# Last pair's down products inside the first FFN chunk, chunk 0's rows normalised in the last search, sixteen score steps ahead of the attention loop

## The chip, the cores and the metric

One NeuronCore of one Trainium2 chip runs the whole program. The metric is the device time of the program in microseconds (us), median of the runs shown. Five engines work beside each other, each through its own list in order: TensorE (PE in the profile, its weight loads PEld), VectorE (DVE), ScalarE (ACT), GpSimd (POOL) and SyncE (SP, which here only issues transfers). They wait for each other by semaphores. PE writes into PSUM, eight banks of 128 x 512 float32.

## The reference

Four layers act in a row on 1024 rows of 512 numbers (2 batches of 512 tokens), each as x = x + layer(layernorm(x)).

```python
# 1: gated layer with pruning, I = 1376
s = silu(x @ w_gate.T)
s[the k = I // 2 entries of a row with the smallest |s|] = 0
y = (s * (x @ w_up.T)) @ w_down.T
# 2 and 4: FFN with 4-bit codes, I = 1792, groups of 128 rows
w = (codes - zeros) * scales
y = (silu(x @ gate) * (x @ up)) @ down
# 3: attention, 32 heads of 16
y = softmax(q @ k.T / 4) @ v @ ow + ob
```

## The kernel before, in words

The 1024 rows are eight **tiles** of 128 rows; two tiles are a **pair**, four are a **chunk** (`CHUNKS` = 2). A product of float32 precision is made of three float16 products (`mm3`, lines 1439 to 1441: high x high, high x low, low x high), so every operand is split into a high part (ACT copies it to float16) and a low part (DVE or POOL subtracts).

**Layer 1** goes pair by pair. Gate and up products of a pair; then a search for the threshold that keeps half of each row: `count` on ACT (line 667, sums of signs against a guess) and `step` on DVE (lines 936 and 939, the next guess) alternate, six looks a pair; `mask`, `largest`, `finish`, `verify` and `prune` on DVE then find the threshold exactly and zero the small entries. The pruned rows are turned by PE (`turn`, line 1448, 11 transposes a tile), split by ACT and DVE (`fill_h`, lines 651 and 901), and multiplied with the down weights (`pair_down`, 33 products a tile); DVE adds the result to x (`down_added`, line 1094). The down products of a pair run under the search of the next one. The search of the last pair (tiles 6 and 7) has no next pair: it is spread over the first chunk of layer 2, one piece behind each block (`last_pair`), and its products run behind that chunk.

**Layers 2 and 4**, the FFNs, go by chunks: `ffn_chunk(f, c)` is FFN f on chunk c, and there are four calls: (0,0), (0,1), (1,0), (1,1). A chunk has 14 **blocks** of 128 middle columns (`FB`). In a block PE makes 8 groups of 2 products (line 1590), in the order gate 0, up 2 of the block before, gate 1, up 3 of the block before, up 0, gate 2, up 1, gate 3, through banks 4 to 7, and between them the 12 down products of the block two before (`down`). Gate 0 and up 0 go to ACT (line 756), the six others are scaled and added by DVE (lines 1180 and 1191), and DVE also multiplies gate with up (line 1197), ACT does silu and the high part (761, 765), POOL the low part (542). Down products gather in banks 0 to 3 over the chunk; `last_down` (1628, 1632) ends it. A bank can be written again only after its reader is done: that is how PE, two or three groups ahead, is held to DVE's pace. In FFN 0, POOL also decodes the down codes, one piece a block.

Before a chunk its rows are normalised: statistics and reciprocal root on DVE (`ln_stats`, `ln_variance`, `better_root` three times, or all at once in `ln_rstd`), the rows themselves (`ln_normed`, 1079), 16 transposes on PE (`turn_rows`, 1537), the high part on ACT (`norm`, 750), the low part on DVE (`ln_low`, 1088). For chunks (0,1) to (1,1) this is laid into the blocks of the chunk ahead where the rows are ready. In chunk (0,1) they are not: its tiles 6 and 7 are those of the last pair.

The end of a chunk in FFN 0 is added to x by DVE from banks 0 to 3 (`ffn_added`, 1219). In FFN 1 ACT copies the banks out and POOL adds them (`row_out`, `add_rows`, `row_sum`), in the first two blocks of the chunk behind.

**Layer 3.** 12 units of query, key and value products for each batch. The scores are computed twice: once to get each row's maximum (PE `scores`, 1725, two of 48 rows of the array a step; DVE `maxes`, 1340), and again turned, with the maximum taken off, for the exponentials (PE `scores_t`, 1738; ACT `exps`, 818; PE `weigh`, 1752). 128 steps; the first kind is `AHEAD` = 12 steps ahead of the second. The first 12 steps of maxima run between the 8 query and key units of batch 1, whose results DVE takes out of PSUM (`qkv_evict`, 1319). Behind the loop DVE divides by the sums (`divide`, 1387), in an order fixed by transfers on SP's queue (`move_context`), and adds the projected rows (`projected`, 1351).

All this is an order written out by hand; nothing plans it. The functions of each engine stand in one block: `sync`, `gpsimd`, `scalar`, `vector`, `tensor`.

## Time and profile before

| | us |
|---|---|
| median of 3 runs | 846.89 (845.48 to 847.25) |
| the profiled execution | 848.42 |
| its span in the trace | 846.6 |
| PE busy | 797.0 (94%) |
| DVE busy | 691.9 (82%) |
| ACT busy | 429.9 (51%) |
| POOL busy | 440.7 (52%) |
| chain that ended last | PE 59%, DVE 24%, ACT 6%, issue 4%, POOL 4% |

The span runs from the first to the last instruction in the trace; the execution's time has 1.8 us more around it. Stages by the trace: layer 1 to 178, chunk (0,0) from 186 to 283, the last pair's products and the rows of the next chunk to 307, chunk (0,1) to 399, attention to 663, chunks (1,0) and (1,1) to the end. A busy share says little here, since PE is nearly always busy; what counts is where PE stands idle or at its lower clock, and what ended that.

### The profile page before, as it was taken

The page shows a single profiled execution, that of the slowest core. Times are in us where ns is not written, and L with a number is a line of the kernel's source. Part 1 is how long each engine was busy: PE and PEld are TensorE (multiplying, and loading weights), DVE is VectorE, ACT ScalarE, POOL GpSimd, SP SyncE. Part 2 cuts the span into 40 slices and gives each one's busy share as a digit, 9 for nine tenths or more (in the row PEclk, how much of TensorE's full clock was granted, in tenths as well). Part 3 has the DMA queues.
Part 4 walks back from the last instruction along what each step waited for, and adds up shares of the span by engine and source line. Part 5 has one row for each costly group of instructions (what it writes and reads, how often), then busy time and mean ns, then how long its engine had stood idle before and what let it go on. Part 6 is the DMA issues. An engine that isn't in the chain of part 4 may idle for free.

```text
span 846.6 us, 11812 instructions
## 1 busy us (share of the span) xinstructions
PE 797.0 (94%) x4073; PEld 330.1 (39%) x4073; DVE 691.9 (82%) x1201; ACT 429.9 (51%) x588; POOL 440.7 (52%) x648
## 2 busy tenths in 40 slices
PE   8999999988899969999999999998999899999997
PEld 4545554543334524444533211111123344444443
DVE  7786746759999768898857799998998789878875
ACT  6786556465334224443302488885873544444442
POOL 0387877965676207766664948944802221223211
PEclk9999999999999989999999999998999999999999
DMA  9755543331222050000170103214533000000001
GB/s 366 228 150 153 159 144 107 107 105 38 57 58 55 1 223 1 1 1 1 38 112 2 36 17 64 61 30 52 47 27 29 0 1 1 1 26 26 1 1 50
DMA packets 49337, 54.54 MB, mean 64 GB/s; under 512 B 11660, under 2 KB 40316, under 8 KB 49276
## 3 DMA queue, kind: packets, MB, share of 16 engines
q1 hardware_dynamic: 41980, 47.86, 20.7%
q0 software_dynamic: 7296, 5.91, 4.2%
q8 instruction: 32, 0.52, 0.3%
q14 instruction: 29, 0.24, 0.1%
HBM read 41.02 MB, written 2.10 MB: 51 GB/s over the span
## 4 chain that ended last, share of the span: by engine, by line
PE 59%; DVE 24%; ACT 6%; issue 4%; POOL 4%; DMA 2%; SPq 0%; DVEq 0%; ACTq 0%
PE ps L1590 16%; DVE work L1340 13%; PE ps L1439 12%; PE ps L1441 11%; PE ps L1440 11%; ACT work L667 3%; PE ps L1752 3%; DMA x<-in_x 2%; PE ps L1725 2%; DVE wa L1180 2%; DVE wa L1191 2%; POOL work L542 1%; POOL wa L563 1%; PE ps L1537 1%; DVE work L948 1%
## 5 line engine op out<-in xcount | busy, mean ns | idle before, releaser
L1590 PE MATMUL ps<-work,wf 128*128 128x512 f16 x896 | 233.2, 384 | 11.2 <-ACT wa L756 3.8
L542 POOL TENSOR_TENSOR work<-work 128x512 f16<-128x512 f32 x56 | 64.9, 1159 | 218.0 <-ACT work L765 218.0
L1340 DVE TENSOR_REDUCE work<-ps 128x1 f16<-128x512 f32 x256 | 159.4, 682 | 11.0 <-PE ps L1725 10.7
L818 ACT ACTIVATE wa<-ps 128x1024 f32<-128x1024 f32 x128 | 126.6, 1025 | 50.9 <-PE ps L1738 50.9
L1180 DVE SCALAR_TENSOR_TENSOR wa<-ps,work,wa 128x512 f32<-128x512 f32 x168 | 125.1, 745 | 23.0 <-PE ps L1590 15.8
L1191 DVE SCALAR_TENSOR_TENSOR wa<-ps,work,wa 128x512 f32<-128x512 f32 x168 | 125.3, 746 | 14.2 <-PE ps L1590 7.7
L1590 PEld LDWEIGHTS ps<-work,wf 128*128 128x128 f16 x896 | 85.6, 99 | 126.4 <-ACT wa L756 8.6
L756 ACT ACTIVATE wa<-ps,work 128x512 f32<-128x512 f32 x112 | 76.1, 679 | 99.5 <-PE ps L1590 99.5
L1439 PE MATMUL ps<-wa,work 128*128 128x512 f16 (+1 forms) x328 | 120.8, 368 | 3.7 <-DVE work L1051 2.0
L1441 PE MATMUL ps<-wa,work 128*128 128x512 f16 (+1 forms) x328 | 120.8, 368 | 0.0
L1440 PE MATMUL ps<-wa,work 128*128 128x512 f16 (+1 forms) x328 | 120.7, 368 | 0.0
L1439 PE MATMUL ps<-wf,work 128*128 128x512 f16 x208 | 79.0, 380 | 6.0 <-POOL work L542 5.3
L1725 PE MATMUL ps<-work 48*128 48x512 f16 x224 | 70.5, 390 | 10.9 <-DVE work L1340 8.2
L1441 PE MATMUL ps<-wf,work 128*128 128x512 f16 x208 | 78.8, 379 | 0.0
L1440 PE MATMUL ps<-wf,work 128*128 128x512 f16 x208 | 78.8, 379 | 0.0
L761 ACT ACTIVATE work<-wa 128x512 f32<-128x512 f32 x56 | 35.3, 630 | 79.9 <-DVE wa L1180 79.8
L667 ACT ACTIVATE work<-work,cur 128x1376 f16<-128x1376 f32 x48 | 68.8, 1435 | 6.3 <-DVE cur L939 3.3
L515 POOL TENSOR_TENSOR work<-work 128x256 int32<-128x256 int32 x56 | 48.7, 869 | 43.1 <-DMA work<-in_gate_w 36.6
L1738 PE MATMUL ps<-work 49*128 49x512 f16 x224 | 58.3, 387 | 0.5 <-ACT wa L818 0.5
L1725 PEld LDWEIGHTS ps<-work 48*128 48x128 f16 x224 | 16.5, 93 | 99.1 <-DVE work L1340 88.8
L765 ACT ACTIVATE work<-work 128x512 f16<-128x512 f32 x56 | 35.3, 630 | 29.8 <-DVE work L1197 27.8
L1439 PEld LDWEIGHTS ps<-wa,work 128*128 128x128 f16 x328 | 32.2, 98 | 39.3 <-DVE work L1051 2.4
(153 smaller groups left out, 1193.5 us busy)
## 6 DMA issues: line engine op xcount, KB each, us to landing
work<-in_gate_z SPq DMA_DIRECT2D x28, 128.0 KB, 2.9
work<-in_gate_w SPq DMA_DIRECT2D x28, 128.0 KB, 3.1
work<-in_up_z SPq DMA_DIRECT2D x28, 128.0 KB, 2.9
work<-in_up_w SPq DMA_DIRECT2D x28, 128.0 KB, 3.0
work<-in_down_z SPq DMA_DIRECT2D x28, 128.0 KB, 3.0
work<-in_down_w SPq DMA_DIRECT2D x28, 128.0 KB, 2.2
work<-in_down_s SPq DMA_DIRECT2D x28, 128.0 KB, 2.9
work<-in_qkvw SPq DMA_DIRECT2D x1, 3072.0 KB, 10.1
```

The costliest lines, as they stand in the source:

```text
L542: pool.tensor_tensor(h_t[b][1], h_f[b], h_t[b][0], ALU.subtract).then_inc(hf_lo, 1)
L667: act.activation(scratch16[:, j, :], v_abs[n % 2][:, j, :], ACT.Sign, scale=-1.0, bias=cur[:, j:j + 1], accum_out=signs[:, j:j + 1]).then_ ...
L756: act.activation((gate_sum, up_sum)[k][b], ps[:, 4, :], ACT.Copy, scale=(gate_scale, up_scale)[k](0, ib)).then_inc(act_evicted, 1)
L818: act.activation(probs[kb % PB][:, t % 2, :, :], ps[:, 3 + t % 2 * 2:5 + t % 2 * 2, :], ACT.Exp, scale=HD ** -0.5).then_inc(exp_done, 1)
L1180: dve.scalar_tensor_tensor(gate_sum[n % 2], ps[:, (6, 5, 7)[g - 1], :], gate_scale(g, n), gate_sum[n % 2], ALU.mult, ALU.add).then_inc(dve ...
L1191: dve.scalar_tensor_tensor(up_sum[n % 2], ps[:, (6, 5, 7)[g - 1], :], up_scale(g, n), up_sum[n % 2], ALU.mult, ALU.add).then_inc(dve_evict ...
L1340: dve.tensor_reduce(maxima[:, p % 2, at:at + 1], ps[:, r % 3, :], AX, ALU.max).then_inc(max_done, 1)
L1439: pe.matmul(dst, st[0], mv[0], start=first, stop=False)
L1440: pe.matmul(dst, st[0], mv[1], start=False, stop=False)
L1441: return pe.matmul(dst, st[1], mv[0], start=False, stop=last)
L1590: mm = pe.matmul(ps[:, bank, :], w[:, g, ib * P:(ib + 1) * P], x_in[part][:, g, :], start=part == 0, stop=part == 1)
L1725: pe.matmul(ps[:, r % 3, :], stack_of(0, slot, 1)[rows, 0, qt * P:(qt + 1) * P], stack_of(1, slot, 1)[rows, 0, :], start=True, stop=True). ...
```

## The change

1. **Rows of chunk 0.** DVE's `ln_normed(0)` stands behind the first step of the last search instead of behind the fourth; PE turns all four tiles ahead of the second row's down products; DVE's `ln_low(0)` and the step `LOOKS - 2` stand ahead of the chunk. ACT's `count` for that step stands ahead of the chunk too, and the last count is cut into two halves, behind blocks 0 and 1.
2. **Last pair.** Behind block 9 (`BREAK`) of chunk (0,0) all engines do the last pair's turns, splits and down products; block 8's down products are moved into that place, and block 10 has none. Both tiles gather in bank 7 (`DO`). DVE does statistics and root of tiles 4 to 6 there, of tile 7 in blocks 10 to 12, and normalises in blocks 11 to 13. PE turns the rows at the end of the chunk. The stretch between chunks (0,0) and (0,1) is gone.
3. **Chunk (0,0)'s result** is copied out by ACT and added by POOL in the first blocks of chunk (0,1).
4. **Attention.** `AHEAD` is 16: each half of a query or key unit has one whole step of scores behind it, and ACT, not DVE, takes the 8 units of batch 1 out of PSUM (`Identity` with scale and bias).

```diff
-    AHEAD = 12
+    AHEAD = 16
+    BREAK = 9
-        row_sum = [work[:, at + j * H:at + (j + 1) * H] for j in range(CH)]
+        row_sum = [xn] + 2 * [[work[:, at + j * H:at + (j + 1) * H] for j in range(CH)]]
...
-        EARLY = ((0,), (1, 2), (3,), (4, 5), (6,), (7, 8), (9,), (10, 11))
-
         def early(n, half):
-            parts = [(t, j) for t in EARLY[n] for j in range(2)]
-            at = len(parts) // 2
-            return parts[at:] if half else parts[:at]
+            return [(2 * n + half, j) for j in range(2)]
...
             def attn_parts(n):
+                if n < 2:
+                    add_rows(0, ((0, 1), (2, 3))[n])
...
             norm(0, x_t[0])
-            ffn_chunk(0, 0, lambda n: count(PAIRS - 1, LOOKS - 2 + n) if n < 2 else None)
-            for j in range(2):
-                for g in range(GB):
-                    fill_h(g, (4, 6, 5)[g])
+            count(PAIRS - 1, LOOKS - 2)
+
+            def last_pair(n):
+                if n < 2:
+                    count(PAIRS - 1, LOOKS - 1, (n,))
+                if n == BREAK:
+                    for j in range(2):
+                        for g in range(GB):
+                            fill_h(g, (4, 6, 5)[g])
+
+            ffn_chunk(0, 0, last_pair)
...
+            act.wait_ge(bias_loaded, 16)
             for n in range(8):
+                i = QK_ORDER[n]
+                act.wait_ge(qkv_mm, UNITS + n + 1)
...
+                act.activation(qk_full[n % 2], ps[:, unit_bank(1, n), :], ACT.Identity, scale=1.0 / WS,
+                               bias=bias_qk[:, i:i + 1]).then_inc(qkv_out, 1)
                 qk_high(1, n)
...
                 if n + 1 < PAIRS:
                     fill_x(t + 3)
+                else:
+                    ln_normed(0, range(CH))
...
                 else:
-                    ln_normed(0, range(CH))
+                    ln_low(0, x_t)
                     down_added(t - 1, DO)
+                    step(n, LOOKS - 2)
...
-                if n == 9:
-                    ln_stats(sel, 1, range(2))
...
+                if n == BREAK:
+                    for g in range(GB):
+                        fill_h(g, (4, 6, 5)[g])
+                    for g in range(GB):
+                        if g == GB - 1:
+                            down_added(TILES - 2, DO)
+                        fill_h(g, (4, 6, 5)[g])
+                    dve.wait_ge(da_added, TILES - 1)
+                    ln_stats(sel, 1, range(3))
+                    ln_rstd(sel, 0, 3)
+                    down_added(TILES - 1, DO)
+                if n == BREAK + 1:
+                    dve.wait_ge(da_added, TILES)
+                    ln_stats(sel, 1, range(3, 4))
+                    ln_variance(sel, 3, 4)
+                if BREAK + 1 <= n < BREAK + 1 + NEWTON:
+                    better_root(sel, 3, 4)
+                if n > BREAK + 1 and n < FB:
+                    ln_normed(1, {11: (0,), 12: (1,), 13: (2, 3)}[n])
...
                     def first_rows(g):
-                        if g == GB - 1:
+                        if g == 0:
                             pe.wait_ge(ua_used, TILES)
-                            turn_rows(0, range(2))
-                        if g == GB:
-                            turn_rows(0, range(2, CH))
+                            turn_rows(0)
...
+                            if between is not None and n == BREAK + 1 and late == "U3":
+                                pe.wait_ge(da_added, TILES)
                             for_dve(n, late)
-                        if n >= 2:
+                        if n >= 2 and (between is None or n != BREAK + 1):
                             down(n - 2, k)
...
+            def last_pair_down(down):
+                pe.wait_ge(pruned, TILES - 1)
+                pe.wait_ge(act_evicted, 2 * (BREAK + 1))
+                turn(PAIRS - 1, 0, 0, 4)
+                for j in range(2):
+                    down(BREAK - 1, j)
+                pe.wait_ge(dve_evicted, dve_turn(BREAK, "U1") + 1)
+                turn(PAIRS - 1, 0, 1, 6)
+                turn(PAIRS - 1, 0, 2, 5)
+                pe.wait_ge(dve_evicted, dve_turn(BREAK, "G3") + 1)
+
+                def second_row(g):
+                    if g == 0:
+                        for j in range(2, CH):
+                            down(BREAK - 1, j)
+                        pe.wait_ge(da_added, TILES - 1)
+
+                pair_down(PAIRS - 1, (4, 6, 5), DO, DO, "h", second_row)
```

How the lists of the engines move at three places. **PE, end of the last search.** L1439 to L1441 are down products, L1448 turns pruned rows, L1537 turns the four tiles of chunk 0. Before:

```order
L1441 MATMUL ps<-wa,work 128x512
L1537 MATMUL ps<-ident,work 128x128 x8
L1439 MATMUL ps<-wa,work 128x512
L1440 MATMUL ps<-wa,work 128x512
L1441 MATMUL ps<-wa,work 128x512
L1439 MATMUL ps<-wa,work 128x512
L1440 MATMUL ps<-wa,work 128x512
L1441 MATMUL ps<-wa,work 128x512
L1439 MATMUL ps<-wa,work 128x512
L1440 MATMUL ps<-wa,work 128x512
L1441 MATMUL ps<-wa,work 128x512
L1537 MATMUL ps<-ident,work 128x128 x8
```

With the change (line numbers are nine higher):

```order
L1450 MATMUL ps<-wa,work 128x512
L1457 MATMUL ps<-ident,work 128x128 x3
L1546 MATMUL ps<-ident,work 128x128 x16
L1448 MATMUL ps<-wa,work 128x512
L1449 MATMUL ps<-wa,work 128x512
L1450 MATMUL ps<-wa,work 128x512
```

The 16 transposes of rows, eight behind two thirds of the second tile's products and eight at their end, now stand together ahead of all of them.

**DVE, behind block 9 of chunk (0,0).** L1180 and L1191 are the additions of a block, L1197 its product. Before:

```order
L1180 SCALAR_TENSOR_TENSOR wa<-ps,work,wa 128x512
L1057 BN_STATS stats<-x 128x6 x2
L1191 SCALAR_TENSOR_TENSOR wa<-ps,work,wa 128x512
L1180 SCALAR_TENSOR_TENSOR wa<-ps,work,wa 128x512
L1191 SCALAR_TENSOR_TENSOR wa<-ps,work,wa 128x512
L1197 SCALAR_TENSOR_TENSOR work<-wa,work 128x512
L1180 SCALAR_TENSOR_TENSOR wa<-ps,work,wa 128x512
```

With the change (L1206, L1217, L1223 are the additions and the product, L924 the low parts, L1117 the down results):

```order
L1206 SCALAR_TENSOR_TENSOR wa<-ps,work,wa 128x512
L924 TENSOR_TENSOR work<-ps,work 128x512 x2
L924 TENSOR_TENSOR work<-ps,work 128x384
L924 TENSOR_TENSOR work<-ps,work 128x512 x2
L1117 SCALAR_TENSOR_TENSOR x<-ps,x 128x512
L924 TENSOR_TENSOR work<-ps,work 128x384
L1080 BN_STATS stats<-x 128x6 x3
L1092 MEMSET newton 128x3
```

Where two statistics stood, there are now six splits, the addition of tile 6 and three statistics with a whole root; the addition of tile 7 stands behind that root and ahead of block 10.

**DVE, query and key units of batch 1.** L1340 is a maximum, L1319 takes a unit out of PSUM. Before:

```order
L1340 TENSOR_REDUCE work<-ps 128x1 x3
L1319 TENSOR_SCALAR work<-ps,bias_qk 128x512
L1340 TENSOR_REDUCE work<-ps 128x1 x3
L1319 TENSOR_SCALAR work<-ps,bias_qk 128x512
L1340 TENSOR_REDUCE work<-ps 128x1 x3
L1345 STREAM_TRANSPOSE work<-work 128x32
```

With the change:

```order
L1377 MEMSET work 128x15
L1351 TENSOR_REDUCE work<-ps 128x1 x16
L1356 STREAM_TRANSPOSE work<-work 128x32
L1351 TENSOR_REDUCE work<-ps 128x1 x16
```

The units' copies are gone from DVE's list, and 32 maxima stand there instead of 24.

## Rows read from the trace of the kernel before

**Rows 1.** The page, part 1: busy time of each engine, share of the span.

```profile
PE 797.0 (94%) x4073; PEld 330.1 (39%) x4073; DVE 691.9 (82%) x1201; ACT 429.9 (51%) x588; POOL 440.7 (52%) x648
```

**Rows 2.** Timeline of PE, last search: start, us, instruction, count, idle before.

```profile
172.94 0.38 PE L1439 MATMUL ps<-wa,work 128*128 128x512 f16 x1
...
179.18 1.43 PE L1537 MATMUL ps<-ident,work 128*128 128x128 f32 x8 [0.90 <-DVE work L1079]
...
185.78 1.02 PE L1590 MATMUL ps<-work,wf 128*128 128x512 f16 x4 [2.35 <-issue]
...
197.13 0.39 PE L1439 MATMUL ps<-wf,work 128*128 128x512 f16 x1 [0.63 <-POOL work L542]
```

**Rows 3.** Timeline of DVE in the same stretch.

```profile
170.07 0.16 DVE L936 SCALAR_TENSOR_TENSOR frac<-signs,sums 128x2 f32<-128x2 f32 x1 [3.03 <-ACT work L667]
...
178.21 3.10 DVE L1079 TENSOR_SCALAR work<-x,mean_var,rstd 128x512 f32<-128x512 f32 x4
```

**Rows 4.** Timeline of ACT at the start of the first chunk.

```profile
179.91 1.34 ACT L750 ACTIVATE work<-ps 128x512 f16<-128x512 f32 x2 [2.21 <-PE ps L1537]
...
188.81 1.43 ACT L667 ACTIVATE work<-work,cur 128x1376 f16<-128x1376 f32 x1
```

**Rows 5.** Timeline of PE, last pair's products to the second chunk.

```profile
282.98 0.38 PE L1439 MATMUL ps<-wa,work 128*128 128x512 f16 x1
...
285.36 0.38 PE L1441 MATMUL ps<-wa,work 128*128 128x512 f16 x1
...
304.09 1.12 PE L1537 MATMUL ps<-ident,work 128*128 128x128 f32 x4 [4.19 <-DVE work L1079]
306.62 6.37 PE L1590 MATMUL ps<-work,wf 128*128 128x512 f16 x20 [1.42 <-DVE work L1088]
...
317.88 0.38 PE L1439 MATMUL ps<-wf,work 128*128 128x512 f16 x1 [0.67 <-issue]
```

**Rows 6.** Timeline of PE, the same boundary in the second FFN.

```profile
752.48 1.03 PE L1590 MATMUL ps<-work,wf 128*128 128x512 f16 x4
...
762.60 0.38 PE L1439 MATMUL ps<-wf,work 128*128 128x512 f16 x1 [0.72 <-POOL work L542]
```

**Rows 7.** Windows: us, busy (instructions) of PE, PEld, DVE, ACT, POOL, granted clock, DMA.

```profile
186.00:190.00 4.00, 3.65 (x11) 1.23 (x10) 1.57 (x3) 2.46 (x3) 0.00 (x0) 0.64 0.19 37
224.00:228.00 4.00, 2.98 (x14) 1.19 (x13) 3.83 (x15) 1.73 (x3) 2.62 (x5) 1.00 0.21 67
304.00:308.00 4.00, 2.49 (x8) 1.15 (x8) 1.33 (x3) 0.90 (x2) 0.00 (x0) 0.50 1.02 425
```

**Rows 8.** Timeline of DVE in later blocks of the first chunk.

```profile
251.82 1.27 DVE L1057 BATCH_NORM_STATS2 stats<-x 128x6 f32<-128x512 f32 x2
...
265.11 0.75 DVE L1191 SCALAR_TENSOR_TENSOR wa<-ps,work,wa 128x512 f32<-128x512 f32 x1
...
269.88 0.71 DVE L863 SCALAR_TENSOR_TENSOR newton<-rstd 128x2 f32<-128x2 f32 x1
...
271.10 0.75 DVE L1191 SCALAR_TENSOR_TENSOR wa<-ps,work,wa 128x512 f32<-128x512 f32 x1
```

**Rows 9.** Timeline of PE, query and key products with scores between.

```profile
435.64 0.39 PE L1725 MATMUL ps<-work 48*128 48x512 f16 x1
435.96 0.39 PE L1439 MATMUL ps<-work,wa 128*128 128x512 f16 x1
...
437.36 0.39 PE L1725 MATMUL ps<-work 48*128 48x512 f16 x2
437.68 0.39 PE L1439 MATMUL ps<-work,wa 128*128 128x512 f16 x1
```

**Rows 10.** Timeline of DVE, last maxima and the end of the attention.

```profile
608.77 7.46 DVE L1340 TENSOR_REDUCE work<-ps 128x1 f16<-128x512 f32 x12 [0.22 <-PE ps L1725]
...
637.06 3.35 DVE L1387 RECIPROCAL work<-work 128x512 f32<-128x512 f32 x1 [1.04 <-DMA work<-work]
...
649.61 0.69 DVE L1351 SCALAR_TENSOR_TENSOR x<-ps,x 128x512 f32<-128x512 f32 x1 [1.47 <-PE ps L1441]
```

125 lines of the change are left out of this document (45 added, 80 removed).

## The prediction

> **What bounds the kernel now.** The page's first part says that PE is busy for 94% of the span [rows 1], so the whole time follows PE, and the question is only where PE stands still or runs slowly. I read the chain of waits first: through layer 1 and the FFNs it runs over PE's products or DVE's additions, in the attention loop over DVE's maxima. Then I read the timeline of PE at the two places that the change opens, and of DVE for what each block costs it.
>
> A product of 512 columns starts every (285.36 - 282.98) / 11 = 0.216 us when nothing holds it [rows 5]. At the end of the last search PE stands for 0.90 us for the normalised rows, and for 2.35 us ahead of the first FFN group, when the rows have to come back from ACT and DVE [rows 2]. Between chunks (0,0) and (0,1) the stretch from the last pair's first product to the next chunk takes 306.62 - 282.98 = 23.6 us, with 4.19 and 1.42 us of it idle behind the last tile's rows [rows 5]. Both gaps have a second price: behind them the granted clock is 0.64 and 0.50 of full, where 0.50 is the lower of the two levels, 1.2 GHz, and products take twice as long [rows 7]. The same boundary in the second FFN, where nothing lies between the chunks, shows what is left when both are gone: 762.60 - 752.48 = 10.1 us from the first group to the first down product [rows 6], against 197.13 - 185.78 = 11.35 in chunk (0,0) [rows 2] and 317.88 - 306.62 = 11.26 in chunk (0,1) [rows 5].
>
> **1. Rows of chunk 0 in the last search.** DVE's four normalisations took 3.10 us and now start where DVE waited 3.03 us for ACT's counts [rows 3]; they hide there, late by 0.1 at most. PE's list from 172.94 on is the second tile's 33 products (7.1 us) and 16 transposes (1.75 us at 0.11 each, near the 1.43 us that eight of them show with a late one among them [rows 2]). Nothing of it now waits, so PE is through at 172.9 + 8.9 = 181.8 and starts the chunk there, not at 185.8: 4.0 us gained. What takes the wait's place: ACT does the four high parts (1.34 us for two [rows 4]) from about 177.7 on and then the pair of counts, 2.9 us at 1.43 each [rows 4], so its first eviction comes at about 183.05, some 0.55 us behind what PE would allow, and the last count's second half still delays one silu by about 0.25. I charge 0.8. The clock no longer falls: 11.35 becomes 10.1, a gain of 1.2. Sum -4.4. Bounds: the 0.90 and 2.35 of idle time less the 0.8 give -2.4 if the clock falls all the same; without the charge it is -5.2.
>
> **2. The break.** Removed: 23.6 us. Added inside the chunk: 66 products (14.2) and 22 transposes (2.4), less the 11 transposes that stood in the chunk's end before (1.2), plus 16 row transposes there now (1.7): 17.1 us. Stalls come on top. The first is block 8's down products, which now come 1 us sooner after their block and need POOL's low part; waits of that kind are 0.63 us now [rows 2], and I charge 0.5 more. In the rest of the break the pieces cover each other: the first turned piece needs ACT and DVE for some 1.4 us and has six down products (1.3) and seven transposes (0.8) behind it; the addition of tile 6, which frees bank 7, has 0.3 of transposes and six down products (1.3) behind it.
>
> The second stall is the large one. A DVE block is six additions and a product. With a root step it took 271.10 - 265.11 = 6.0 us, the root step being 271.10 - 269.88 = 1.2 of it, so 4.8 without [rows 8]. PE needs 28 products, 6.03 us. Block 10 now has only 16 products on PE, 3.45 us, but on DVE 4.8 + 0.65 for a statistic (two took 1.27 [rows 8]) + 0.8 for the variance's four small operations + 1.2 = 7.5. Blocks 11 and 12 have 4.8 + 1.2 + 0.6 = 6.6 each, block 13 has 5.8. DVE 26.5 against PE 3.45 + 3 x 6.03 = 21.5: PE is held for 5.0 us, less about 0.9 by which it may run ahead through the banks, so 4.1. DVE's splits, statistics of tiles 4 to 6 and root inside the break (some 10 us) lie under PE's 14.2 us of products and cost nothing; without that cover each would count in full.
>
> So the chunk's end moves by 17.1 + 0.5 + 4.1 = 21.7, and the 23.6 is gone: -1.9. The norms of chunk 1 lie under `last_down` as in the second FFN, where the next group follows at once [rows 6]. Bounds: with no DVE debt -6.0; with none of PE's lead and the first piece's and both bank waits bare (1.4 + 1.0 + 1.0) it is +2.4.
>
> **3. Results added by ACT and POOL.** DVE loses four additions (2.5 us), which lay ahead of the chunk under PE's work: nothing by itself. ACT's four copies and POOL's four additions are what the second FFN's boundary already has, and its first blocks are the 10.1 us above [rows 6]. With PE kept busy up to the boundary, the low clock goes: 11.26 to 10.1, -1.1 (0 to -1.4). The attention weights' transfer now waits for SP's last code transfer in block 12 or 13, which is still before the old start.
>
> **4. Attention.** One score alone costs 435.96 - 435.64 = 0.32 us until the next product starts, and two together cost 437.68 - 437.36 = 0.32 as well [rows 9], since the two use different rows of the array. So sixteen steps ahead in place of twelve are free for PE. DVE has 4 maxima a unit (2.5) in place of 3 and a copy (2.6); ACT, idle there, copies. In the loop a step costs DVE (7.46 + 0.22) / 6 = 1.28 us [rows 10], and four steps fewer are 5.1 us. They come back at the end, where 16 instead of 12 steps of exponentials run without maxima. A step there costs ACT about 1.0, so 4.1 us return and 1.0 stays. DVE's divisions cannot use the rest: the third already waits 1.04 us for a transfer, and the last projected row for PE by 1.47 [rows 10]. I take -0.9; bounds -1.5 (each step PE's 0.8) and +0.2 (1.3 us each, the spacing of exponentials in the present tail).
>
> **Sum:** -4.4 - 1.9 - 1.1 - 0.9 = -8.3 us. Against the profiled execution that is 848.4 to 840.1; that one lies 1.5 above the median of 846.9, so on the median's scale I predict **838.6 us**.
>
> **Rivals.**
> *A, the break is bare* (0.20). The pieces don't cover each other: the first split, the wait of block 8's products and the two waits for bank 7 count in full, 3.4 us, and PE has no lead, 0.9. For it: each turned piece goes through PE, ACT, DVE and PE, and the bank is single. Against it: the list has other products behind each. 838.6 + 4.3 = 842.9.
> *B, DVE catches up* (0.13). The debt of 4.1 vanishes, because PE's waits in the break let DVE start block 10 early. Against it: the addition of tile 7 stands ahead of block 10 on DVE, so DVE cannot start it before PE is through. 838.6 - 4.1 = 834.5.
> *C, the attention gives nothing* (0.06). The tail runs at 1.3 us a step: 839.7.
> *D, the clock falls after the break* (0.04, the slower side). Place: blocks 10 to 14 of chunk (0,0), where PE stands again and again for half a microsecond or one for DVE's banks. If the level drops and stays down for their 112 products, each costs 0.216 more: +24 us, 862.8. It decides from about 39 products at the lower level (8.3 / 0.216). Against it: in the window 224 to 228 PE stood for a whole microsecond within 4 and was granted 1.00 [rows 7]; the falls seen follow 2.35 and 4.19 us. The Trainium skill (TensorE: Matmul & The Clock Gate, A second HAM failure mode: psum-queue depth-cycling) tells of a kernel whose short idle times between groups, while it went round the PSUM banks, were enough to make the clock swing between its levels. By that rule the result would be D's, by the row it is the forecast; the window speaks for the row, hence the small chance.
> *E, no effect* (0.02): the gained time is given back in the attention's start or by POOL in blocks 2 to 5 of chunk (0,1), where it already holds PE a little.
>
> **How the numbers follow.** The forecast has 0.55. The range is 834.0 to 843.4. The range takes in B's 834.5 and A's 842.9, with half a microsecond beyond each for the spread of the runs shown, and so holds C too; outside are D, E and what the bounds of several steps would give together. 0.2% is 1.7 us, about what a measurement of this kernel can tell from no change. Forecast, A, B and C are faster by more: 0.94. E is within: 0.02. D is slower: 0.04.
>
> **What the new profile would show.** Step 1: the 16 transposes start near 173, the first group near 182, PE's granted clock is 1.00 from there on, and the first down product comes near 192.8. Step 2: no idle time above 1.1 us on PE between 246 and 266; then waits for DVE in blocks 10 to 13 that sum to about 4 us; chunk (0,1) starts near 300.6. Step 3: its first down product 10.1 us later. Step 4: the stretch of query and key units is as long as before, the loop's steps 1.28 us each, the tail 4 us longer, and the second FFN starts 8.3 us earlier than now, near 654.6. The forecast is wrong if the boundary between the chunks keeps a wait above 1 us, if the blocks behind the break cost more than 8 us of waiting, or if the granted clock anywhere between 182 and 400 is below 0.95.

## The result, and the profile after

The changed kernel took 837.73 us (median of 4 runs, 837.19 to 839.01), against 847.07 (median of 4, 845.48 to 848.79) for the kernel before: a ratio of 0.9895 with a 95% interval of 0.9878 to 0.9911, so 9.3 us less. The profiled execution took 837.19 us with a span of 835.4 us; that of before took 848.42. So the two traces stand 11.2 us apart, 1.9 more than the medians.

Every row below is of the changed kernel. Its line numbers are others: L1448 to L1450 are the three products of `mm3`, L1457 the turns of pruned rows, L1546 those of normalised rows, L1597 the FFN groups, L1637 `last_down`, L1206 and L1217 DVE's additions, L1102 its normalisation, L1117 `down_added`, L761 ACT's evictions, L545 POOL's low part; the kernels of the experiments differ from these by a few lines more. First the page, part 1, which answers to [rows 1]: PE has 4.8 us less of busy time with as many products, the first sign that low clock went.

```profile
PE 792.2 (95%) x4073; PEld 328.6 (39%) x4073; DVE 682.3 (82%) x1176; ACT 436.2 (52%) x600; POOL 446.1 (53%) x652
```

The timeline of PE from the last search to the first down product, against [rows 2]:

```profile
171.80 1.91 PE L1546 MATMUL ps<-ident,work 128*128 128x128 f32 x16
...
180.67 1.03 PE L1597 MATMUL ps<-work,wf 128*128 128x512 f16 x4
182.59 3.81 PE L1597 MATMUL ps<-work,wf 128*128 128x512 f16 x16 [0.89 <-ACT wa L761]
187.03 2.55 PE L1597 MATMUL ps<-work,wf 128*128 128x512 f16 x10 [0.63 <-ACT wa L761]
190.01 0.60 PE L1597 MATMUL ps<-work,wf 128*128 128x512 f16 x2 [0.43 <-DVE wa L1206]
191.25 0.39 PE L1448 MATMUL ps<-wf,work 128*128 128x512 f16 x1 [0.63 <-POOL work L545]
```

The 16 transposes and 33 products run without a wait, 8.87 us from the first transpose to the first group. The waits of 0.89 and 0.63 us are ACT, which is late because the pair of counts stands ahead of its first eviction; before, the same two were 0.35 and 0.48, so 0.69 more now. The stretch ends at 191.25 instead of 197.13, 5.88 us earlier. But 1.15 us of that was there before the change begins: the last turned piece ahead of these rows started at 172.62 before and at 171.47 now, though nothing ahead of it had changed. The two traces part in layer 1: before, PE waited 2.01 us for DVE at 63.9 and the granted clock fell to 0.56 and 0.59 in the two windows behind it (64 to 68 us); in the changed kernel's trace it waited 1.49 us there and the clock stayed at 1.00. The trace of the first experiment, made from the kernel before, shows no fall there either, and that of the run with more work on DVE, made from the changed kernel, shows one (behind 2.48 us). So this is a difference of executions, not of kernels. So the part itself gave 4.73.

The timeline of PE through the break, the blocks behind it and the next chunk, against [rows 5]:

```profile
244.46 0.60 PE L1457 MATMUL ps<-ident,work 128*128 128x128 f32 x4
245.96 0.39 PE L1448 MATMUL ps<-wf,work 128*128 128x512 f16 x1 [0.90 <-POOL work L545]
...
264.77 4.38 PE L1597 MATMUL ps<-work,wf 128*128 128x512 f16 x18
...
269.59 0.61 PE L1597 MATMUL ps<-work,wf 128*128 128x512 f16 x2 [0.43 <-DVE wa L1206]
270.82 0.39 PE L1448 MATMUL ps<-wf,work 128*128 128x512 f16 x1 [0.63 <-POOL work L545]
274.09 0.61 PE L1597 MATMUL ps<-work,wf 128*128 128x512 f16 x2 [0.50 <-DVE wa L1217]
278.11 0.39 PE L1448 MATMUL ps<-wf,work 128*128 128x512 f16 x1 [0.40 <-POOL work L545]
...
299.16 0.38 PE L1637 MATMUL ps<-wf,work 128*128 128x512 f16 x1
299.55 1.04 PE L1597 MATMUL ps<-work,wf 128*128 128x512 f16 x4
...
309.63 0.38 PE L1448 MATMUL ps<-wf,work 128*128 128x512 f16 x1 [0.67 <-issue]
```

From 246 to 264.8 PE doesn't stand once. Behind it come eight waits that the timeline names, 3.3 us in all. Between the last product of one chunk (299.16) and the first of the next (299.55) nothing is left of the 4.19 and 1.42 us. The windows show the clock of the same stretch, where [rows 7] had 0.64 and 0.50 (granted clock, in parts of full speed: the figure behind the five busy times):

```profile
182.00:186.00 4.00, 3.41 (x15) 1.33 (x16) 3.70 (x7) 2.87 (x5) 3.57 (x6) 1.00 0.51 120
266.00:300.00 34.00, 30.61 (x143) 12.96 (x142) 31.16 (x54) 12.18 (x21) 17.55 (x25) 1.00 0.47 163
300.00:304.00 4.00, 3.65 (x17) 1.28 (x15) 2.74 (x5) 2.35 (x4) 2.44 (x2) 1.00 0.00 0
```

The timeline of DVE from the break on, the first additions of blocks 10 to 13 and two that follow them, against [rows 8]:

```profile
248.53 1.16 DVE L924 TENSOR_TENSOR work<-ps,work 128x512 f16<-128x512 f32 x2 [1.95 <-ACT work L656]
...
265.40 0.69 DVE L1117 SCALAR_TENSOR_TENSOR x<-ps,x 128x512 f32<-128x512 f32 x1 [3.24 <-PE ps L1450]
266.00 0.74 DVE L1217 SCALAR_TENSOR_TENSOR wa<-ps,work,wa 128x512 f32<-128x512 f32 x1
...
273.28 0.75 DVE L1217 SCALAR_TENSOR_TENSOR wa<-ps,work,wa 128x512 f32<-128x512 f32 x1
...
279.27 1.05 DVE L1102 TENSOR_SCALAR work<-x,mean_var,rstd 128x512 f32<-128x512 f32 x1
280.25 0.74 DVE L1217 SCALAR_TENSOR_TENSOR wa<-ps,work,wa 128x512 f32<-128x512 f32 x1
...
287.19 0.74 DVE L1217 SCALAR_TENSOR_TENSOR wa<-ps,work,wa 128x512 f32<-128x512 f32 x1
...
293.38 1.59 DVE L1217 SCALAR_TENSOR_TENSOR wa<-ps,work,wa 128x512 f32<-128x512 f32 x2
```

DVE works without a pause from 265.40 to 296: blocks of 7.3, 7.0, 6.9 and 6.2 us, 27.4 in all. It stands 3.24 us ahead of tile 7's addition, and starts block 10 only behind it.

The attention, against [rows 9] and [rows 10]. The turns of eight maxima (STREAM_TRANSPOSE) are its clock: one comes every eight steps.

```profile
555.12 0.21 DVE L1356 STREAM_TRANSPOSE work<-work 128x32 f16<-128x32 f16 x1
...
565.32 0.21 DVE L1356 STREAM_TRANSPOSE work<-work 128x32 f16<-128x32 f16 x1
...
580.15 0.21 DVE L1356 STREAM_TRANSPOSE work<-work 128x32 f16<-128x32 f16 x1
...
610.76 0.21 DVE L1356 STREAM_TRANSPOSE work<-work 128x32 f16<-128x32 f16 x1
...
626.91 3.35 DVE L1396 RECIPROCAL work<-work 128x512 f32<-128x512 f32 x1 [6.20 <-DMA work<-work]
```

Eight steps take 10.20 us here (565.32 - 555.12), and 10.30 before. The eight steps that end at 580.15 take 14.83 and have four reciprocals in them; I come back to them. Behind the last turn (610.76) DVE's third large reciprocal waits 6.20 us for a transfer, where it waited 1.04 before. From DVE's last clearing ahead of the first maximum (424.23) to its first addition in the second FFN (653.13) the attention takes 228.90 us instead of 231.85; below, every time of the attention is this one.

Stage by stage the two traces differ by 1.15 (layer 1, unchanged), 4.73 (rows of chunk 0), 1.19 (break), 1.18 (ramp of chunk (0,1)) and 2.95 (attention), 11.2 in all. Without the first, 10.05 are the change's; the attention's part is one that varies between executions, as the experiments show. The medians give 9.3; the runs of either kernel scatter by more than the 0.8 that is left.

### The profile page after: what moved, and what is told of

It reads as the page before. It is cut to its first block, busy times and chain, and to the rows that moved or that the text cites. A ratio compares the mean times of both kernels' runs of the same rounds, so it can differ in the third digit from the quotient of the medians.

```text
span 835.4 us, 11806 instructions
## 1 busy us (share of the span) xinstructions
PE 792.2 (95%) x4073; PEld 328.6 (39%) x4073; DVE 682.3 (82%) x1176; ACT 436.2 (52%) x600; POOL 446.1 (53%) x652
## 4 chain that ended last, share of the span: by engine, by line
PE 56%; DVE 24%; ACT 6%; issue 6%; POOL 4%; DMA 2%; SPq 0%; DVEq 0%; ACTq 0%
PE ps L1597 14%; DVE work L1351 12%; PE ps L1448 11%; PE ps L1450 11%; PE ps L1449 11%; ACT work L672 3%; PE ps L1765 3%; DVE wa L1206 2%; PE ps L1738 2%; DMA x<-in_x 2%; DVE wa L1217 2%; POOL work L545 1%; POOL wa L572 1%; DVE work L971 1%; PE ps L1457 1%
## 5 line engine op out<-in xcount | busy, mean ns | idle before, releaser
L1597 PE MATMUL ps<-work,wf 128*128 128x512 f16 x896 | 230.8, 380 | 9.5 <-ACT wa L761 4.5
L545 POOL TENSOR_TENSOR work<-work 128x512 f16<-128x512 f32 x56 | 64.8, 1158 | 200.5 <-ACT work L770 200.5
L1206 DVE SCALAR_TENSOR_TENSOR wa<-ps,work,wa 128x512 f32<-128x512 f32 x168 | 125.2, 745 | 19.9 <-PE ps L1597 12.4
L1217 DVE SCALAR_TENSOR_TENSOR wa<-ps,work,wa 128x512 f32<-128x512 f32 x168 | 125.3, 746 | 14.2 <-PE ps L1597 7.8
L1597 PEld LDWEIGHTS ps<-work,wf 128*128 128x128 f16 x896 | 84.0, 98 | 124.8 <-DVE wa L1217 10.1
L761 ACT ACTIVATE wa<-ps,work 128x512 f32<-128x512 f32 x112 | 76.1, 679 | 103.5 <-PE ps L1597 103.5
L1448 PE MATMUL ps<-wa,work 128*128 128x512 f16 (+1 forms) x328 | 120.2, 367 | 3.3 <-DVE work L1074 1.5
L1450 PE MATMUL ps<-wa,work 128*128 128x512 f16 (+1 forms) x328 | 120.1, 366 | 0.0
L1448 PE MATMUL ps<-wf,work 128*128 128x512 f16 x208 | 79.1, 380 | 8.5 <-POOL work L545 7.9
L1450 PE MATMUL ps<-wf,work 128*128 128x512 f16 x208 | 78.9, 379 | 0.0
L518 POOL TENSOR_TENSOR work<-work 128x256 int32<-128x256 int32 x56 | 46.5, 830 | 42.1 <-DMA work<-in_gate_w 35.4
L1448 PEld LDWEIGHTS ps<-wa,work 128*128 128x128 f16 x328 | 32.0, 98 | 38.8 <-DVE work L1339 2.2
```

The source lines that it names most:

```text
L545: pool.tensor_tensor(h_t[b][1], h_f[b], h_t[b][0], ALU.subtract).then_inc(hf_lo, 1)
L761: act.activation((gate_sum, up_sum)[k][b], ps[:, 4, :], ACT.Copy, scale=(gate_scale, up_scale)[k](0, ib)).then_inc(act_evicted, 1)
L1206: dve.scalar_tensor_tensor(gate_sum[n % 2], ps[:, (6, 5, 7)[g - 1], :], gate_scale(g, n), gate_sum[n % 2], ALU.mult, ALU.add).then_inc(dve ...
L1217: dve.scalar_tensor_tensor(up_sum[n % 2], ps[:, (6, 5, 7)[g - 1], :], up_scale(g, n), up_sum[n % 2], ALU.mult, ALU.add).then_inc(dve_evict ...
L1448: pe.matmul(dst, st[0], mv[0], start=first, stop=False)
L1450: return pe.matmul(dst, st[1], mv[0], start=False, stop=last)
```

## The experiments

Medians are of 4 to 12 runs. The kernel before had medians of 846.2 to 847.1 in the batches in which they were made, so a difference of less than about 1 us from the changed kernel's 837.73, which was measured in one batch only, says little by itself. A stretch that is told in hundredths is from the profiled execution, one of each kernel. Most stretches repeat there to 0.1 us, in kernels that share them. The attention doesn't: with 12 steps ahead in the old form it took 231.85, 231.89 and 231.32 us in three kernels, and with 16 ahead and the same loop 228.90, 228.54, 228.92, 229.57 and 230.05 in five. What varies is the 16 steps around the four reciprocals, where the clock falls: 26.04 to 26.58 us with 12 ahead, 24.99 to 26.19 with 16. The windows of the changed kernel there, and then of the kernel of the sixth experiment, whose loop is the same:

```profile
574.00:576.00 2.00, 1.85 (x11) 0.33 (x11) 1.88 (x4) 0.78 (x1) 1.56 (x4) 0.53 0.37 53
576.00:578.00 2.00, 2.00 (x14) 0.29 (x7) 0.38 (x1) 0.35 (x2) 2.00 (x5) 0.61 0.91 84
```

```profile
574.00:576.00 2.00, 2.00 (x11) 0.20 (x8) 1.48 (x3) 1.02 (x1) 1.97 (x5) 0.50 0.48 58
576.00:578.00 2.00, 2.00 (x13) 0.32 (x12) 0.79 (x2) 0.35 (x1) 2.00 (x5) 0.50 0.88 76
578.00:580.00 2.00, 2.00 (x13) 0.29 (x14) 1.10 (x2) 0.67 (x1) 2.00 (x5) 0.60 0.65 118
```

Behind the same waits (0.90, 1.02 and 1.02 us) the clock is low in two windows of the first and in four of the second (572 to 574 has 0.70).

**Rows of chunk 0 alone**, on the kernel before.

```diff
+                else:
+                    ln_normed(0, range(CH))
...
-                        if g == GB - 1:
+                        if g == 0:
                             pe.wait_ge(ua_used, TILES)
-                            turn_rows(0, range(2))
-                        if g == GB:
-                            turn_rows(0, range(2, CH))
+                            turn_rows(0)
...
-            ffn_chunk(0, 0, lambda n: count(PAIRS - 1, LOOKS - 2 + n) if n < 2 else None)
+            count(PAIRS - 1, LOOKS - 2)
+            ffn_chunk(0, 0, lambda n: count(PAIRS - 1, LOOKS - 1, (n,)) if n < 2 else None)
```

> The kernel before with part 1 alone (rows of chunk 0 normalised behind the first step of the last search, their transposes ahead of the second row's products, two halves of the last count behind blocks 0 and 1). Theory: the prediction's term of 4.4 us; the new kernel's trace shows 4.7 between the last turned piece and the first down product, and nothing behind it gives any back, so 847.1 - 4.7 = 842.4 us, with the first group 8.9 us behind the start of the transposes and the clock at 1.00 behind it. Rival: in blocks 0 to 8 of the first chunk DVE's search holds PE (blocks of 6.4 to 7.8 us where PE's 28 products need 6.05), so that the chunk follows DVE and an earlier start of PE is lost again; then the last pair's products start at the old time and the kernel stays above 846.

Measured: 841.47 us (840.39 to 842.69), ratio 0.9937 (0.9920 to 0.9954), 5.4 us less than before (846.92 in that batch). In its trace DVE's products of blocks 0 to 12 keep their distances of before to 0.02 us but one, which is 0.23 shorter. So the rival falls: the chunk is held by DVE block for block, yet DVE itself starts it earlier, and all of the gain arrives.

**The maxima 12 steps ahead again**, on the changed kernel; ACT keeps the units.

```diff
-    AHEAD = 16
+    AHEAD = 12
+        EARLY = ((0,), (1, 2), (3,), (4, 5), (6,), (7, 8), (9,), (10, 11))
```

> The new kernel with the maxima 12 steps ahead again, in the old pattern; ACT still takes the units of batch 1 out of PSUM. The traces give the attention 2.9 us less in the new kernel than before: 4 loop steps and a longer tail (1.0 by the prediction), 10.20 in place of 10.30 us for eight steps (1.3 over the loop), and a shorter stretch of low clock around the four reciprocals (1.3). Theory: all three hang on where the maxima stand against the other steps, so 837.7 + 2.9 = 840.6 us, the eight steps at 10.30 again. Rival 1, the prediction as written: 838.6. Rival 2: the gain comes from ACT taking over the units' copies: 837.7, unchanged.

Measured: 838.94 us (838.31 to 840.46), ratio 0.9910 (0.9893 to 0.9926), 1.2 above the changed kernel. By the median this is rival 1, and 1.7 us short of the theory. The trace gives more: the attention takes 231.55 us, 2.65 more than in the changed kernel's trace. Two parts of that repeat in every trace: the way to the third turn is 4.95 us longer and the tail behind the last turn 4.60 shorter, 0.35 together, and eight steps take 10.30 us again. The third, the 16 steps around the reciprocals (26.23 us, against 25.03 in the changed kernel), is the one that varies, so that the distance of the maxima sets its length is not shown. Rival 2 falls: ACT's taking the units is worth 0.3 (the way to the third turn is 53.89 us in place of 54.22).

**Rows of tiles 4 to 6 normalised inside the break**, on the changed kernel.

```diff
                     ln_rstd(sel, 0, 3)
+                    ln_normed(1, range(3))
                     down_added(TILES - 1, DO)
...
-                if n > BREAK + 1 and n < FB:
-                    ln_normed(1, {11: (0,), 12: (1,), 13: (2, 3)}[n])
+                if n == FB - 1:
+                    ln_normed(1, range(3, 4))
```

> The new kernel with the rows of tiles 4 to 6 normalised inside the break, where DVE waits 3.24 us for PE, and not in blocks 11 to 13. Theory, DVE's debt: blocks 10 to 13 took DVE 27.4 us where PE needs 21.5; 2.8 us of that go (1.05, 1.05 and about 0.7), and PE follows DVE there, so the chunk ends 2.4 to 2.8 us earlier: 835.1 us. Rival: the waits in these blocks are bank and POOL waits of PE's own order, and the copies in blocks 11 and 12 are covered: 837.5, unchanged.

Measured: 834.86 us (832.47 to 836.47), ratio 0.9858 (0.9835 to 0.9881), 2.9 less than the changed kernel; in the trace the stretch from the product of block 0 to that of the next chunk's last is 2.24 us shorter. Its timeline of DVE:

```profile
262.10 1.46 DVE L1102 TENSOR_SCALAR work<-x,mean_var,rstd 128x512 f32<-128x512 f32 x3
264.88 0.69 DVE L1117 SCALAR_TENSOR_TENSOR x<-ps,x 128x512 f32<-128x512 f32 x1 [1.33 <-PE ps L1451]
```

Three rows cost 1.46 us where DVE stood anyway (the wait of 3.24 is now 1.33), 0.49 each. In blocks 11 and 12 one had cost 1.05. Behind 278 PE doesn't wait any more until the next chunk. The debt is shown: what is taken from DVE there comes off the time.

**Nothing between the pieces**, on the changed kernel.

```diff
-                turn(PAIRS - 1, 0, 0, 4)
-                for j in range(2):
+                for j in range(CH):
                     down(BREAK - 1, j)
+                turn(PAIRS - 1, 0, 0, 4)
...
                     if g == 0:
-                        for j in range(2, CH):
-                            down(BREAK - 1, j)
                         pe.wait_ge(da_added, TILES - 1)
```

> The new kernel with all twelve down products of block 8 ahead of the turns, so that nothing lies between the turns and the first split, nor behind the last products of tile 6 while its addition frees bank 7. Theory (rival A's pricing): the first split (about 1.4 us from the turn's end to DVE's low part, less the 0.8 of seven transposes) and the addition of tile 6 (0.7 and the way to it) count bare, less the wait of 0.9 for POOL's low part, which stays: +1.5 to +2.4 us, 839.6. Rival: DVE, which waits 3.24 us for PE inside the break, sets the end of it in any order: 837.7.

Measured: 839.93 us (838.00 to 840.89), ratio 0.9918 (0.9900 to 0.9935), 2.2 above the changed kernel; the break is 2.24 us longer in the trace (27.18 in place of 24.94 from product to product). Its timeline of PE shows the three waits that the twelve products had covered:

```profile
246.88 0.38 PE L1448 MATMUL ps<-wf,work 128*128 128x512 f16 x1 [1.54 <-POOL work L545]
249.47 1.36 PE L1457 MATMUL ps<-ident,work 128*128 128x128 f32 x11
251.58 0.38 PE L1448 MATMUL ps<-wa,work 128*128 128x512 f16 x1 [0.74 <-DVE work L924]
...
260.61 0.38 PE L1448 MATMUL ps<-wa,work 128*128 128x512 f16 x1 [0.55 <-DVE x L1117]
```

This is rival A's mechanism: the order with cover is worth 2.2 us. A had priced it at 3.4, and 0.9 for PE's lead on top.

**More work on DVE behind the break**, on the changed kernel, to test rival D.

```diff
                     better_root(sel, 3, 4)
+                if BREAK + 1 <= n < FB:
+                    better_root(sel, 3, 4)
+                    better_root(sel, 3, 4)
```

> The new kernel with two more Newton steps of tile 7's root on DVE behind each of blocks 10 to 13 (three small operations each, 1.2 us with the slow first one, some 8 us in all), to see how far PE may be held behind the break before the clock falls. Theory, DVE's debt: the chunk ends later by what DVE gets more, 6 to 9 us: 845 us, and the granted clock stays at 1.00, since PE's single waits stay near 1.5 us. Rival D's mechanism: repeated waits of a microsecond or two make the clock fall in blocks 11 to 13; each of their products then costs up to 0.216 us more, but DVE's blocks of 9 us hide a part of it: granted clock below 0.9 in some window of 270 to 305, and 848 us or more.

Measured: 843.98 us (841.82 to 845.99), ratio 0.9964 (0.9951 to 0.9978), 6.3 above. The timeline of PE has longer waits, and the windows stay at full clock:

```profile
276.98 0.60 PE L1600 MATMUL ps<-work,wf 128*128 128x512 f16 x2 [2.06 <-DVE wa L1217]
...
285.49 0.60 PE L1600 MATMUL ps<-work,wf 128*128 128x512 f16 x2 [1.73 <-DVE wa L1217]
```

```profile
274.00:278.00 4.00, 1.94 (x10) 0.70 (x8) 3.69 (x12) 0.69 (x1) 1.18 (x3) 1.00 0.38 93
```

PE was busy for half of that window and the granted clock was 1.00, as in all others up to 314. Blocks 10 to 13 took 33.7 us from product to product where the changed kernel has 26.9, so PE follows DVE (its added operations are 7.1 us by their durations, and the blocks are 6.8 us longer), and the clock isn't in it.

**The last pruning inside the break**, on the changed kernel.

```diff
-                if n == 8:
-                    prune(TILES - 1)
                 if n == BREAK:
                     for g in range(GB):
                         fill_h(g, (4, 6, 5)[g])
+                        if g == 0:
+                            prune(TILES - 1)
```

> The new kernel with DVE's last pruning (tile 7) behind the first split of the break, where DVE waits 1.95 us for ACT, and not behind block 8. Theory: blocks 0 to 8 of the first chunk follow DVE's search (6.4 to 7.8 us a block where PE needs 6.05), so block 8 gets shorter by what DVE held it (6.89 - 6.05 = 0.8 us), and the 1.6 us of the pruning are hidden in the break: 836.9 us. Rival: the turns of tile 7 come 4 us behind the first split and now wait for the pruning, or block 8 is held by POOL's low part: 837.7, unchanged.

Measured: 836.92 us (834.67 to 838.67), ratio 0.9883 (0.9861 to 0.9905). Block 8 fell from 6.89 to 5.62 us and the break grew by 0.08. The medians can't tell 0.8 us from nothing; the trace's 1.12 us for the chunk can.

**Idle products in the gap**, on the kernel before.

```diff
                 if g == GB:
+                    pe.wait_ge(da_added, TILES - 1)
+                    keep_busy(36)
                     turn_rows(1, range(2, CH))
+                    keep_busy(12)
```

> The kernel before with 48 idle products of 256 columns on PE while it waits between the last pair's products and chunk (0,1), 36 in the wait of 4.19 us and 12 in that of 1.42; nothing else changes, and their results aren't used. Theory (the prediction's third term): the 1.2 us that the ramp of chunk (0,1) lost (11.26 us against 10.1) are the price of the low clock alone, so the chunk's first group starts where it did and its first down product comes 10.1 us behind it; 845.9 us, which the medians can hardly tell from 847. Rival: the ramp is longer because DVE and ACT come late to it: 11.2 again with a granted clock of 1.00.

Measured: 845.16 us (843.79 to 846.67), ratio 0.9986 (0.9977 to 0.9995). Its timeline of PE and the window of the same stretch:

```profile
302.84 1.47 PE L1506 MATMUL ps<-ident 128*128 128x256 f16 x12
304.42 1.04 PE L1590 MATMUL ps<-work,wf 128*128 128x512 f16 x4
...
314.50 0.38 PE L1439 MATMUL ps<-wf,work 128*128 128x512 f16 x1 [0.68 <-issue]
```

```profile
304.00:308.00 4.00, 3.55 (x18) 1.27 (x17) 2.23 (x4) 1.38 (x2) 0.00 (x0) 1.00 1.00 418
```

The ramp takes 10.08 us, as after the change, with the clock at 1.00 where [rows 7] have 0.50. From product to product the boundary is 34.74 us instead of 36.37: the low clock behind one gap cost 1.63 us, 1.18 in the ramp and 0.45 in the last rows' transposes and the way to the first group. I had expected that second part to be nothing.

**The four reciprocals of the attention loop**, on the changed kernel, each run with another spacing. The maxima 14 steps ahead belong to the same question.

```diff
-                if 80 <= t - AHEAD < 80 + CH:
+                if 80 <= t - AHEAD < 80 + 4 * CH and (t - AHEAD) % 4 == 0:
```

> The new kernel with DVE's four reciprocals of batch 0's sums (0.86 us each) behind every fourth step of the attention loop, not behind four steps in a row. In the new kernel PE waits 0.90, 1.02 and 1.02 us for DVE there, the granted clock falls to 0.53 and 0.61 in the two windows behind it, and DVE, which sets the loop's pace, then waits 1.74 us for PE. Theory: with one reciprocal at a time PE isn't held long enough for the clock to fall; the 3.4 us of the reciprocals stay and 1.7 us go: 836.0 us, and the granted clock is 1.00 in all windows of the loop. Rival: the loop costs what DVE has to do, and low clock on PE is covered: 837.7, with the eight steps around the reciprocals together as long as now.

Measured: 842.82 us (842.17 to 843.91), ratio 0.9959 (0.9943 to 0.9974), 5.1 slower than the changed kernel. In the loop the theory held: 23.16 us for the 16 steps in place of 25.03, clock 1.00 in every window. But at the end of the attention PE and DVE waited for the later sums, PE 5.70 us in one piece, with the clock at 0.50 from 612 to 618; from the last turn to the second FFN it took 49.9 us instead of 42.4. I had priced only the loop.

```diff
-    AHEAD = 16
+    AHEAD = 14
```

> The new kernel with the maxima 14 steps ahead, 28 halves spread evenly over the 16 halves of the units; ACT still takes the units. Eight steps of the loop take 10.30 us with 12 steps ahead and 10.20 with 16. Theory, alignment: what counts is where DVE's turn of eight maxima (every eighth step) falls against PE's steps, so 14 gives some value of its own that needn't lie between. Rival, depth: more steps ahead make the loop quicker, so 14 gives 10.25. The four reciprocals come 2 steps earlier against the turns. By either the kernel is at 838.9 - 0.5 = 838.4 us, half of what 12 steps cost; if the loop falls to another alignment with 10.35 or more, 839.3.

Measured: 839.69 us (838.91 to 841.61), ratio 0.9925 (0.9905 to 0.9945); eight steps at 10.20. So depth alone isn't it, and the alignment with 14 is as good as with 16. The attention takes 231.55 us with 12 steps, 230.74 with 14 and 228.90 with 16: the first two steps shorten the time to the last turn by 4.75 us, since the quicker steps and, in this trace, a shorter stretch around the reciprocals (25.05 us) come with them, and lengthen the tail by 3.94; the second two give 2.50 and take 0.66. The tail is the same to 0.02 us in all traces with 16 ahead in which the last reciprocal stands at the same step, so its uneven growth is real; why it grows so is open.

```diff
-                if 80 <= t - AHEAD < 80 + CH:
+                if 74 <= t - AHEAD < 86 and (t - AHEAD - 74) % 3 == 0:
```

> The new kernel with the four reciprocals behind steps 74, 77, 80 and 83 of the attention loop (in the new kernel 80 to 83; in the run that spread them over 80 to 92 the loop was 1.9 us shorter, but the sums came late and the end of the attention 7.5 us longer). Theory: the loop gets its 1.9 us again, since PE isn't held long enough for the clock to fall, and the last reciprocal stands where it stood, so that nothing behind it moves: 835.8 us. Rival: the transfers of batch 0's last sums aren't in by step 74, DVE waits for them with PE behind it, or the tail has its time from elsewhere: 837.7 or more.

Measured: 836.27 us (835.23 to 838.61), ratio 0.9874 (0.9859 to 0.9890). The tail stayed at 42.4, so it was the late sums. But the loop gained nothing in the profiled run: the clock fell twice, and 16 steps took 25.79 us. That run took the longest of the four, with a mean granted clock of 0.995; the others had 0.998, 1.000 and 0.998, and took 835.23, 835.48 and 837.06 us.

**All moves together**: those of the third and sixth experiment, the reciprocals at 74 to 83, and finish, verify and prune one to a block.

```diff
                 if n == 5:
                     finish(last)
+                if n == 6:
                     verify_rows()
-                if n == 6:
+                if n == 7:
                     verify(last)
-                if n == 7:
+                if n == 8:
                     prune(TILES - 2)
```

> The new kernel with all moves that shortened it: rows of tiles 4 to 6 normalised inside the break (2.9 us by the medians, 2.2 in the trace), the last pruning there too (0.8, 1.1), the reciprocals at steps 74 to 83 (1.9), and with the pruning's place free the steps finish, verify and prune spread one to a block over blocks 5 to 8 (block 5 took 7.8 us with two of them, and DVE then waits 0.66 us; 0.5 to 0.8). Theory: they are at different places of one chain and add up: 837.7 - 2.5 - 1.0 - 1.9 - 0.6 = 831.7 us. Rival: the two moves into the break share its idle time on DVE (10.3 us in five pieces), and the pruning pushes the normalised rows past the last products: 833.5.

Measured: 831.53 us (831.00 to 833.55), ratio 0.9829 (0.9814 to 0.9843). The chunk part is 3.97 us shorter in the trace than in the changed kernel. The loop took no low clock this time, with the very spacing at which it had in the run before, and the attention took 226.70 us. Its five runs have mean granted clocks of 0.999 or 1.000, but one has 0.995, and that one took longest (833.55). So, by these means, with this spacing the clock falls in some executions of one kernel and not in others, and a part of what separates two medians here is how often it fell.

```diff
-                if 74 <= t - AHEAD < 86 and (t - AHEAD - 74) % 3 == 0:
+                if 71 <= t - AHEAD < 87 and (t - AHEAD - 71) % 4 == 0:
```

> All moves together, with the four reciprocals behind steps 71, 75, 79 and 83, four steps apart and with the last one where it was. Spread over every fourth step the loop took no low clock; three steps apart it did in one run (granted clock 0.79 to 0.92 in the windows around them) and not in the other. Theory: four steps apart always holds the clock at 1.00, and the 16 steps around them take 23.2 us as in the best run: 831.5 us or a little less, and highest of its times below 833. Rival: by step 71 the last pair's sums of batch 0 aren't in, DVE waits for their transfer by a microsecond or more with the loop behind it: 832.5 or more.

Measured: 833.92 us (833.47 to 834.77), ratio 0.9851 (0.9833 to 0.9868). The theory fell, and not by its rival: DVE never waited for the sums. The clock fell twice in the profiled run, and the other three have a mean clock of 0.997, below the 0.999 and 1.000 of four of the five runs above. PE's timeline and the windows around the first fall:

```profile
552.32 0.39 PE L1741 MATMUL ps<-work 48*128 48x512 f16 x1 [0.38 <-DVE work L1353]
...
558.00 0.39 PE L1741 MATMUL ps<-work 48*128 48x512 f16 x1 [1.02 <-DVE work L1353]
```

```profile
556.00:558.00 2.00, 0.89 (x6) 0.10 (x3) 2.00 (x4) 1.94 (x3) 0.00 (x0) 1.00 0.00 0
558.00:560.00 2.00, 2.00 (x11) 0.31 (x11) 1.73 (x3) 1.51 (x2) 0.00 (x0) 0.60 0.15 33
560.00:562.00 2.00, 2.00 (x13) 0.42 (x13) 0.88 (x2) 0.45 (x1) 0.00 (x0) 0.55 0.35 45
```

One wait of 1.02 us lies ahead of it. In the run that spread the reciprocals over steps 80 to 92, where the clock never fell in the loop, the two longest waits were 0.90 each; but with all moves together it stayed at 1.00 behind one of 1.02 as well, so the length doesn't decide.

## Why the prediction was right, and where its terms were off

The median of 837.73 lies 0.9 under the forecast of 838.6 and inside its range. That it is so near is partly luck: step 2 gave 0.7 us less than forecast and step 4 about 2 more, and the two stand against each other in the sum. By its steps:

- **Step 1, -4.4.** Measured 4.73 in the trace, and 5.4 by medians when made alone. The mechanism was right in each piece: first group 8.87 us behind the first transpose (8.9 forecast), ACT's lateness 0.69 against the same waits before (0.8 charged), ramp 10.58 with that lateness in it, 0.50 more than chunk (0,1)'s without (10.1 and 0.8 forecast). The absolute times came 1.15 us earlier than the forecast's for the fall in layer 1, outside the change.
- **Step 2, -1.9.** Measured 1.19. The cover held, as the run without it shows (2.2 us); DVE's debt is the large term, as the third experiment shows. The term that was mis-sized is that debt: DVE needed 27.4 us for blocks 10 to 13 and not 26.5, since a normalisation took 1.05 us where I took 0.6. That 0.9 is enough for the 0.7 that is missing, but no run separates it from the other terms.
- **Step 3, -1.1.** Measured 1.18: 10.08 us from the first group to the first down product. The idle products show that the clock alone does it. From 182 to 400 no window has a granted clock below 1.00, where the prediction had named 0.95 as a sign of being wrong.
- **Step 4, -0.9, bounds -1.5 to +0.2.** Measured 2.95 in the two traces, outside its bounds: this is the step that missed. What it priced came out as priced: the way to the third turn, with the loop's four steps in it, 5.28 us (5.1 forecast), the tail 4.59 (4.1), net -0.7. It put the rest of the loop at nothing, and that gave 2.26 us. Some 0.7 of it is that eight steps take 10.20 us and not 10.30, in every trace with 14 or 16 ahead (eleven turns, of which one took 10.54 here); the other 1.55 is the stretch around the four reciprocals, 25.03 us in place of 26.58. I had read neither as something that could move. But the 1.55 is in part luck of the executions that were profiled: the same loop took 26.05 and 26.19 us there in two other kernels, with the clock low for longer. Over all traces the step lies between 1.3 and 3.35 us, above the 0.9 in every pair; by medians it is about 1.5, 1.2 for the distance and 0.3 (by the trace) for the units. How much the distance of the maxima does to the clock is open, and so is why a turn takes 0.10 us less.
- **The sum.** 10.05 us of trace against 8.3 forecast, and 9.3 by medians.

**The rivals.** A was wrong by the cover. C and E were wrong: the tail grew by 4.59 us for four steps, 1.15 each where C has 1.3, and neither the attention's start nor chunk (0,1) gave anything back. B was wrong by the row that the text gave against it: DVE stood 3.24 us for tile 7 and could start nothing early. D didn't occur behind the break, and with waits of 2.06 us there it still didn't. But its case was weighed on too few rows. The prediction said that the falls seen follow waits of 2.35 and 4.19 us; the kernel before has two more, the one in layer 1 behind 2.01 us and one in the attention, behind waits of about one microsecond. The timeline of PE there and its windows, of the kernel before:

```profile
581.03 0.39 PE L1725 MATMUL ps<-work 48*128 48x512 f16 x1 [1.02 <-DVE work L1340]
583.25 0.61 PE L1725 MATMUL ps<-work 48*128 48x512 f16 x1 [1.24 <-DVE work L1340]
```

```profile
584.00:586.00 2.00, 2.00 (x9) 0.20 (x8) 0.98 (x2) 1.02 (x1) 1.87 (x5) 0.50 0.72 54
586.00:588.00 2.00, 2.00 (x13) 0.48 (x13) 1.28 (x3) 0.84 (x1) 2.00 (x5) 0.50 0.71 116
```

That is the kind of fall that the Trainium skill tells of (TensorE: Matmul & The Clock Gate, A second HAM failure mode: psum-queue depth-cycling): short idle times are enough. In the attention the trace agrees with it; in the FFN blocks of the run with more work on DVE, which go round the banks too, the trace doesn't: waits up to 2.06 us left the clock at 1.00. D's price was off too: it let 112 products run at the lower level, where the falls in these traces are over after four to eight microseconds. Two of them in the 16 steps around the spread reciprocals made 25.79 and 26.83 us of the 23.16 and 23.20 that these take without, so one cost 1.3 to 1.8 us.

## What to carry to other kernels

A stretch that stands alone between two stages costs its idle time and then the low clock behind it; laid inside a running stage it costs its products, if every wait in it has other products behind it in the list. What it leaves is a debt on the engine that ran beside it, so count that engine's work block by block behind the place, and put what you can into the time in which it stands waiting inside it: two such moves took 2.2 and 1.1 us more out of this kernel. When a chain's spacing changes, look at every place in it where the clock falls, also where the change touches no line, and look there in more than one trace: the same loop lost 1.2 us more in one execution than in another.

## What the hardware showed that I had not expected

- **The clock falls behind short waits in one place and not behind longer ones in another.** In the attention loop the granted clock went down to between 0.50 and 0.55, in the lowest window of each fall, behind waits of 0.68 to 1.24 us. In the FFN blocks three waits of 2.06, 1.73 and 1.73 us, 8.5 us apart, left it at 1.00. With the same instructions at the same spacing it fell in one kernel (waits of 0.68, 0.90 and 1.02 us) and not in another (the same three waits); the mean clocks of single runs, 0.995 to 1.000 in one kernel, suggest that it differs between its executions too. And a fall has no fixed length: behind the same waits two windows of 2 us were low in one trace and four in another. What decides is open.
- **DVE's normalisation takes 0.49 us with POOL idle and up to 1.05 with POOL at work.** In the break three took 1.46 us, while POOL had nothing to do for 20 us; in blocks 11 and 12 each took 1.05 while POOL was decoding. Other single ones beside POOL in the changed kernel's trace took 0.62 to 0.96. The root's first small operation, on 128x1 numbers, took 0.50 to 0.71 us in blocks 10 to 12, where the ones of the break, on 128x3, took 0.16. The Trainium skill (SBUF — State Buffer, Who interferes with whom) tells of a port pair that DVE in its two-port modes and GpSimd hold in turn, each blocking the other for a whole instruction. The durations fit a wait for POOL, but no run here takes POOL's work away at the same place, and no row shows in which mode the normalisation ran.
